# Low-rank products two at a time on two row groups, and the ternary product added between the two halves of the scores

### What is the reference?

```python
x = x + tanh(g_xattn[0]) * L0_xattn(layernorm(x), ctx, ...)      # stage 0, 16 heads
x = x + tanh(g_ffn[0])   * L0_ffn(layernorm(x), ternary, bias, act_scale)   # stage 1
x = x + tanh(g_xattn[1]) * L1_xattn(layernorm(x), ctx, ctx, ...)  # stage 2, 16 heads, one key head
x = x + tanh(g_ffn[1])   * L1_ffn(layernorm(x), W_fc, b_fc, A_fc, B_fc, ...)  # stage 3
...

def _L0_ffn_ref(x, ternary_weight, bias, act_scale):
    x_int = jnp.clip(jnp.round(x / scale), -127, 127)
    return jnp.einsum('bsi,oi->bso', x_int * scale, ternary_weight - 1.0) + bias

def qat_lora_linear(x, W, b, A, B):            # W 1024x256 or 256x1024, rank 16
    base = jnp.einsum('bsi,oi->bso', x, fake_quant_weight(W)) + b
    lora = jnp.einsum('bsr,or->bso', jnp.einsum('bsi,ri->bsr', x, A), B)
    return base + 2.0 * lora
```

### What was edited?

The 8 parts are done as 4 pairs, at the ends of the steps k = 2 to 5. The factors A and B are loaded twice, to partitions 0 to 15 and 32 to 47, and the two products of a pair are issued in turn from the two copies, into banks 6 and 7. ScalarE keeps a pair with one copy of 1024 columns. The weighing of the values in stage 0, which uses bank 7, waits for that copy. VectorE adds the ternary product between the first and the second half of the scores where the step has scores.

```diff
...
         gate3T, gate_b4 = tiled(weight(7, "gate3T"), KT), weight(7, "gate_b4")
 
         wide = sb("wide", [P, max(FT * D + 2 * (D + F), EXPERT)])
-        quant, lora_3 = [wide[:, j * FT * D:(j + 1) * FT * D] for j in range(2)], wide[0:R, FT * D:FT * D + 2 * (D + F)]
-        afc, bfcT, aproj, bprojT = [lora_3[:, a:b] for a, b in ((0, D), (D, D + F), (D + F, D + 2 * F), (D + 2 * F, 2 * D + 2 * F))]
+        quant, lora_3 = [wide[:, j * FT * D:(j + 1) * FT * D] for j in range(2)], [
+            wide[32 * j:32 * j + R, FT * D:FT * D + 2 * (D + F)] for j in range(2)]
+        afc, bfcT, aproj, bprojT = [[rows[:, a:b] for rows in lora_3] for a, b in (
+            (0, D), (D, D + F), (D + F, D + 2 * F), (D + 2 * F, 2 * D + 2 * F))]
 
         ternT_b = tiled(ternT.rearrange("p k n -> p (k n)").bitcast(bf16)[:, 0:SQUARE], KT)
         ident_b = sb("ident_b", [P, P], bf16)
...
-            wait(pe, S["lora_kept"], shown(k - 2, LORA_PARTS))
+            wait(pe, S["lora_kept"], shown(k - 2, LORA_PAIRS))
...
             load_weights(1)
             load_weights(2)
             load_weights(3)
-            sp.dma_start(lora_3, A["lora_3"]).then_inc(w_loaded[3], 16)
+            for rows in lora_3:
+                sp.dma_start(rows, A["lora_3"]).then_inc(w_loaded[3], 16)
             for st in range(4, STAGES):
                 load_weights(st)
             sp.dma_start(raw_mask, A["mask"]).then_inc(w_loaded[6], 16)
...
-        def lora_part(pe, k):
+        def lora_pair(pe, k):
             i = k - 2
-            if not 0 <= i < LORA_PARTS:
+            if not 0 <= i < LORA_PAIRS:
                 return
             if i == 0:
                 weights_in(pe, 3)
             wait(pe, S["lora_kept"], i)
             pe.wait_ge(S["v_ready"], projected_by(k))
+            pe.wait_ge(S["oT_ready"], k)
             wait(pe, S["tern_added"], shown(k - 2))
-            if i < KT * F // SB:
-                k, c = divmod(i, F // SB)
-                last = pe.matmul(ps[:, 6, :], afc[:, k * P:(k + 1) * P], bfcT[:, c * SB:(c + 1) * SB],
-                                 start=True, stop=True)
-            else:
-                for j in range(SB // D):
-                    t = (i - KT * F // SB) * (SB // D) + j
-                    last = pe.matmul(ps[:, 6, j * D:(j + 1) * D], aproj[:, t * P:(t + 1) * P], bprojT,
-                                     start=True, stop=True)
-            last.then_inc(S["lora_done"], 1)
+            for n in range(SB // D):
+                for j in range(2):
+                    part = 2 * i + j
+                    if part < KT * F // SB:
+                        t, c = divmod(part, F // SB)
+                        if n == 0:
+                            pe.matmul(ps[:, 6 + j, :], afc[j][:, t * P:(t + 1) * P], bfcT[j][:, c * SB:(c + 1) * SB],
+                                      start=True, stop=True).then_inc(S["lora_done"], 1)
+                    else:
+                        t = (part - KT * F // SB) * (SB // D) + n
+                        last = pe.matmul(ps[:, 6 + j, n * D:(n + 1) * D], aproj[j][:, t * P:(t + 1) * P], bprojT[j],
+                                         start=True, stop=True)
+                        if n == SB // D - 1:
+                            last.then_inc(S["lora_done"], 1)
         def keep_lora(act, k):
             i = k - 2
-            if not 0 <= i < LORA_PARTS:
+            if not 0 <= i < LORA_PAIRS:
                 return
-            act.wait_ge(S["lora_done"], i + 1)
-            act.mul(lora_sum[:, i * SB:(i + 1) * SB], ps[:, 6, :], 2.0).then_inc(S["lora_kept"], 1)
-
-        VALUE_BIAS_AT = LORA_PARTS + 2
+            act.wait_ge(S["lora_done"], 2 * i + 2)
+            act.mul(lora_sum[:, 2 * i * SB:2 * (i + 1) * SB], ps[:, 6:8, :].rearrange("p g n -> p (g n)"), 2.0)\
+               .then_inc(S["lora_kept"], 1)
+
+        VALUE_BIAS_AT = NB + 2
         def value_bias(pe):
             pe.wait_ge(S["v_ready"], projected_by(VALUE_BIAS_AT))
             pe.wait_ge(S["tern_added"], shown(VALUE_BIAS_AT - 2))
-            pe.wait_ge(S["lora_kept"], LORA_PARTS)
+            pe.wait_ge(S["lora_kept"], LORA_PAIRS)
             for i, st in enumerate((4, 6)):
                 weights_in(pe, st)
                 for k in range(KT):
...
                 pe.wait_ge(S["pT_ready"], 2 * M(b) + 2)
                 pe.wait_ge(S["v_ready"], N(b) + 1)
                 wait(pe, S["oT_ready"], N(b))
+                if a == 0:
+                    wait(pe, S["lora_kept"], shown(b - 1, LORA_PAIRS))
                 for h in range(H):
                     last = pe.matmul(ps[VW * (h % 4):VW * (h % 4 + 1), 7, h // 4 * P:(h // 4 + 1) * P],
                                      v1[:, s, h, :], probsT[:, place(h) * P:(place(h) + 1) * P], start=True, stop=True)
...
                             dve.wait_ge(S["nm_ready"], 2 * b + half + 1)
                         dve.tensor_tensor(exps[:, half * 8 * P:(half + 1) * 8 * P].rearrange("p (i n) -> p i n", n=P),
                                           scores, bc(most, P, 2), ALU.subtract).then_inc(S["less_ready"], 1)
-                beside = a == 0 or a == 1 and b >= 0
-                k = b if a == 0 else b + NB + 1
-                if beside:
+                        if beside and half == 0:
+                            tern_add(dve, k)
+                if beside and not exists(b):
                     tern_add(dve, k)
                 if exists(b - 1):
                     normalise(b - 1, o)
...
```

More of the change, by code:

```diff
@@ L255, in flamingo_program @@
         out_stored = sem("out_stored")
-        W_LOADS = {0: 1, 1: 2, 2: 1, 3: 2, 4: 1, 5: 1, 6: 2, 7: 1}
+        W_LOADS = {0: 1, 1: 2, 2: 1, 3: 3, 4: 1, 5: 1, 6: 2, 7: 1}
         def weights_in(eng, st):
@@ L351, in flamingo_program @@
         LORA_PARTS = (KT * F + FT * D) // SB
+        LORA_PAIRS = LORA_PARTS // 2
         def shown(k, n=NB):
@@ L591, in finish_weights @@
             else:
-                pool.wait_ge(S["lora_kept"], LORA_PARTS)
+                pool.wait_ge(S["lora_kept"], LORA_PAIRS)
                 n = LORA_PARTS // 2 * SB
                 pool.tensor_tensor(w, w, lora_sum[:, j * n:(j + 1) * n], ALU.add).then_inc(S["quant_ready"], 1)
-        def lora_part(pe, k):
+        def lora_pair(pe, k):
             i = k - 2
-            if not 0 <= i < LORA_PARTS:
+            if not 0 <= i < LORA_PAIRS:
                 return
@@ L846, in step @@
                     tern_turn(pe, k)
-                    lora_part(pe, k)
+                    lora_pair(pe, k)
                     if k == VALUE_BIAS_AT:
@@ L934, in step @@
                 o = 1 - s
+                beside = a == 0 or a == 1 and b >= 0
+                k = b if a == 0 else b + NB + 1
                 if a == 0 and b == 1:
```

### What did one profiled run look like?

How to read it: one execution, slowest core, us unless ns; L and a number is a source line. 1 busy time by engine, 2 the same in 40 slices (tenths; PEclk the granted TensorE clock), 3 DMA queues, 4 the chain that set the end, 5 groups by cost and what they waited for, 6 DMA issues and landing times.

```text
span 776.8 us, 16148 instructions; the slowest of 8 cores (772.6 to 776.8 us)
## 1 busy us (share of the span) xinstructions
PE 640.2 (82%) x6506; PEld 458.9 (59%) x6506; DVE 407.1 (52%) x949; ACT 276.4 (36%) x517; POOL 235.0 (30%) x339
## 2 busy tenths in 40 slices
PE   6999986998986999899999766899975995666554
PEld 5777764786863658777877544687754542222223
DVE  2788872577865112676767387467664141111112
ACT  1536351344552222455544212365552221111110
POOL 2174635404934112344434023001111532111121
PEclk9999996599986999999999889899997696655778
DMA  8960000000030000000000087000003999999991
GB/s 213 328 225 3 1 2 0 1 2 1 2 109 1 0 1 0 2 2 3 2 3 2 3 273 269 1 2 1 2 1 119 273 326 351 349 348 343 343 329 62
DMA packets 12040, 83.48 MB, mean 107 GB/s; under 512 B 3376, under 2 KB 4784, under 8 KB 7344
## 3 DMA queue, kind: packets, MB, share of 16 engines
q1 hardware_dynamic: 8096, 80.48, 31.1%
q0 software_dynamic: 2560, 1.06, 0.6%
q10 hardware_dynamic: 1312, 0.92, 0.5%
HBM read 79.82 MB, written 1.05 MB: 104 GB/s over the span
## 4 chain that ended last, share of the span: by engine, by line
PE 53%; DMA 17%; issue 11%; DVE 9%; ACT 6%; POOL 3%; SPq 0%; DVEq 0%; POOLq 0%; ACTq 0%
DMA weights_early<-in_experts 10%; DMA expert_slot<-in_experts 6%; PE ps L759 5%; PE ps L711 4%; PE ps L1089 4%; PE ps L1650 4%; PE ps L1661 4%; PE ps L767 3%; PE ps L777 2%; PE ps L755 2%; PE ps L1117 2%; PE ps L804 2%; PE ps L1035 2%; ACT wide L1210 2%; PE ps L1863 2%
## 5 line engine op out<-in xcount | busy, mean ns | idle before, releaser
L301 POOL TENSOR_TENSOR veps<-mv,const 128x1 f32<-128x1 f32 x56 | 12.6, 224 | 236.4 <-DVE mv L296 228.8
L947 DVE TENSOR_REDUCE nm<-ps 128x8 f32<-128x1024 f32 x48 | 58.5, 1219 | 29.8 <-PE ps L759 29.5
L1964 DVE COPY o_part<-ps 128x256 f32<-128x256 f32 x32 | 13.6, 425 | 115.5 <-PE ps L1882 108.1
L1831 POOL DMA_DIRECT2D o_all<-o_part x64 | 32.1, 506 | 121.1 <-DVE o_part L1964 121.1
L759 PEld LDWEIGHTS ps<-kT,qm 32*128 32x128 f32 x768 | 49.4, 196 | 21.7 <-issue 21.7
L952 DVE TENSOR_TENSOR probs<-ps,nm 128x1024 f32<-128x1024 f32 x48 | 58.8, 1224 | 1.7
L759 PE MATMUL ps<-kT,qm 32*128 32x128 f32 x768 | 58.9, 294 | 0.0
L767 PE MATMUL ps<-const,probs 128*128 128x128 f32 x384 | 53.1, 284 | 3.5 <-ACT probs L865 3.4
L865 ACT ACTIVATE probs<-probs 128x1024 f32<-128x1024 f32 x48 | 49.6, 1056 | 12.1 <-DVE probs L952 11.9
L915 ACT COPY probs<-ps 128x1024 f32<-128x1024 f32 x48 | 47.6, 1031 | 6.7 <-PE ps L767 6.5
L767 PEld LDWEIGHTS ps<-const,probs 128*128 128x128 f32 x384 | 45.7, 147 | 7.3 <-ACT probs L865 5.9
(11 more groups left out here) (264 smaller groups left out, 1437.1 us busy)
## 6 DMA issues: line engine op xcount, KB each, us to landing
weights_early<-in_experts SPq DMA_DIRECT2D x12, 2048.0 KB, 28.0
expert_slot<-in_experts SPq DMA_DIRECT2D x8, 2048.0 KB, 41.8
wide<-in_experts SPq DMA_DIRECT2D x3, 2048.0 KB, 33.4
weights_mid<-in_experts SPq DMA_DIRECT2D x3, 2048.0 KB, 36.2
after_slot<-in_experts SPq DMA_DIRECT2D x3, 2048.0 KB, 40.0
groups_slot<-in_experts SPq DMA_DIRECT2D x3, 2048.0 KB, 43.4
weights_early<-in_weights SPq DMA_DIRECT2D x1, 2377.5 KB, 27.7
weights_early<-in_weights SPq DMA_DIRECT2D x1, 2180.0 KB, 18.6
```

The costliest lines, as they stand in the source:

```text
L947: dve.tensor_reduce(most, scores, AX.X, ALU.max).then_inc(S["max_done"], 1)
L1831: eng.dma_start(o_all[CT * t + e:CT * t + e + 1, :, :], o_part[CT * t:CT * t + NB, i:i + 1, :])\
```

### How long did it take before?

| what | value |
|---|---|
| median of 3 runs | 781.18 us (777.62 to 781.34) |
| profiled execution | 778.65 us, span 776.8 us on the slowest core |
| cores | 772.6 to 776.8 us, mean granted clock 0.882 to 0.901 |
| busy share of the span | PE 82%, DVE 52%, ACT 36%, POOL 30% |
| chain that ended last | PE 53%, DMA 17%, issue 11%, DVE 9%, ACT 6%, POOL 3% |

### What happened to the run time?

New time over old: 0.9926, so faster.

The changed kernel takes 0.9926 of the time before, with a 95% interval of 0.9903 to 0.995: 775.05 us median against 781.18 us. That is 5.8 us by the ratio. 777.0 us was forecast, with 773.5 to 781.5 us as the range. For the kernel before such spans exist only from the later executions that were measured beside the first experiments, and there it is 775.8 us, so the mean core gained 7.8 us. In those later executions the kernel before also took about 1 us longer than in the first ones (782.0 us against 781.0 us, both means), so beside the 7.8 us stand 6.8 us of time, not 5.8.

A forecast was written before the change was run, and what follows sets the result against it. From 25 to 190 us TensorE bounds most steps; VectorE is nearly full in steps 4 and 5. Terms: 0.3 + 4.0 + 1.1 = 5.4 us, or 3.4; 4.2 taken, so 777.0 us, range 773.5 to 781.5.

The forecast's parts named there:

- the clock came back at a fixed time: Steps 7 and 8: clock returns at a fixed time, not after fixed work; 4.0 us shrink to 2.0, sum to 3.4.
- Steps 2 to 5: Ends of these steps: a pair on two row groups takes what one part takes, about 1.2 us; no gain or loss.
- The moved add brings 0.3 us in these steps: In steps 4 and 5 the values' projection no longer waits 0.81 us for the ternary product; 0.3 us gained together.
- Step 6: Loses its part, 1.1 us, but TensorE then waits 3.18 us for GpSimd's quantised tokens; only that wait grows.
- Steps 7 and 8: At the lower clock each loses a part of 2.07 us, TensorE goes on without a wait; gain 2 x 2.0 us.
- step 9: Back at full clock, this step loses its part; gain 1.1 us.
- The fear that a longer wait before 120 us lowers the clock earlier: Strongest opposite case: 16-row pairs do not overlap and the longer wait brings the low clock earlier; gain eaten, 783 us.

The follow-up runs named there:

- the first experiments: The earliest follow-up runs, beginning with the changed kernel with the ternary product added after both halves again: 0.9936 of the time before.

### Why was the prediction right, and where its sum was off?

The direction and the range were right; the size was forecast as 4.2 us and came out as 5.8. The terms had summed to 5.4 us, and to 3.4 if the clock came back at a fixed time; the 4.2 were a choice between them. That choice leaned the wrong way: the clock came back earlier, and the mean core gained 7.8 us. So part of the nearness is luck.

**The main cause is the loss of the four 16-row products at the ends of steps 6 to 9**, two of which took 2.07 us each at the lower clock. With such products put back there alone, the kernel took 1.0009 of the time before (interval 0.9985 to 1.0032). With only the position of the ternary add changed it took 0.9995. With only the pairing changed it took 0.9936 (0.9895 to 0.9977), 5.4 us less on the mean core.

**Steps 2 to 5 neither gain nor lose by the pairs: right.** It was argued from score products that overlap on two row groups. A pair takes 1.13 us, as one part of 16 rows did; with both of its products on one row group it takes 1.98 us. The Trainium skill, in "TensorE: Matmul & The Clock Gate", section "Why this matters for your kernels", states that matmuls of few rows run at the same time when they lie in distinct groups of 32 partitions; the trace agrees, by these two numbers.

**The moved add brings 0.3 us in these steps: wrong in sign there.** The wait of 0.81 us before the values' projection did go, but VectorE was the limit there, and steps 4 and 5 grew from 13.8 us to 14.1 and 14.2. The add pushes the second half's small operation on the maxima back until it falls on GpSimd's addition of the ternary bias to x (0.73 us), and it takes 0.65 us instead of 0.23. That the add's place is the cause is shown: with it moved alone the two steps took 14.1 and 14.2 us, with it put back 13.8 each. That the two engines are in each other's way is read from rows that overlap: in both steps the small operation starts 0.1 us after GpSimd's and ends with it, at 76.95 against 76.92 us in one of them. No run took GpSimd's operation away. The Trainium skill, in "SBUF — State Buffer", section "Who interferes with whom", says that a VectorE `tensor_scalar` can enter a two-port mode if its operands allow it, that it then contends with GpSimd for the port pair they share, and that the second to issue is blocked; the trace is in keeping with it, with 76.30 us for the start on VectorE against 76.19 on GpSimd. Over the whole kernel the moved add is no loss, for a reason that was not looked for. Alone it left the time as it was and took 1.0 us off the mean core. On top of the pairs it took off 2.4 us (770.4 to 768.0), of which the difference between the measurements, about 1 us, can be a part.

**Step 6 gains 1.1 us that only lengthen the wait for GpSimd's tokens: right.** The time from the addition of the sixth attention output to x to that of the seventh, which holds the end of step 6, fell from 12.6 to 11.5 us. The wait before the tokens of step 7 are turned was 3.2 to 3.6 us on the eight cores and is 4.2 to 5.0 us now, 1.2 us longer on the mean.

**Steps 7 and 8 give 4.0 us and step 9 gives 1.1: too small for the whole change.** This is the term of the sum that was mis-sized. The stretch that holds the three, from the seventh of these additions to the ninth, fell from 47.0 to 40.4 us on the mean core, though it holds the wait that grew by 1.2; without that growth it fell by 7.8 us, against the 5.1 forecast. With only the pairing changed it fell to 42.7 us, which is 5.4 us without the growth of the wait (1.1 us there), close to the forecast. I had priced each part by its own duration at the clock it ran at, and as the alternative I let the clock come back at a fixed time, which would have given less. It came back earlier: from 128 to 154 us the granted clock was 0.57 to 0.67 before and 0.67 to 1.00 after, and between 100 and 200 us it was at the lower level for 26.5 us before and 15.4 us after on the mean core. One 16-row part at the end of step 8 alone, 2.07 us long, brought the mean core from 768.0 to 774.1 us. In its profiled execution six cores had a clock of 0.58 to 0.67 in that stretch. An equally wide part of 128 rows, on other data, in the same place left the mean core at 768.5 us and the clock at 0.86 to 1.00. The Trainium skill, in "TensorE: Matmul & The Clock Gate", section "What's actually happening", says that the clock follows how busy TensorE has been. By that rule the two parts would have acted alike, since they kept TensorE busy for 2.07 and 1.91 us. They did not, by the two executions that there are of the full-height part, and here the measurement decides; that the rows are the reason, and not the data, is not shown.

**The fear that a longer wait before 120 us lowers the clock earlier** did not come true: the wait grew by 1.2 us, and the low clock still began between 118 and 124 us on all cores. Where stage 0 was made 3.0 us slower, by putting both products of each pair on one row group, it began at 121.7 to 123.8 us.

**Less reached the time than the cores gained.** Against the same executions of the kernel before, the mean core gained 7.8 us and the time 6.8. The clock comes back on some cores at once and on others late (1.00 on two cores, 0.67 to 0.69 on three), and the time is that of the last core.

What stays open is how the gain divides between the products' own time and the clock: the cores of one execution differ by more than the two do. What the moved add does to the clock behind it is open too.

### What carries over to other kernels?

In a stretch where the clock is low, take a small product's own duration as the least that it costs. Here two products of 16 rows, 2 us in all, cost 6 us on the mean core, and an equally wide pair of 128 rows next to nothing. Products of few rows go better where TensorE is otherwise well used, and in pairs on two row groups a second one came free (1.13 us for a pair, 1.12 us for one part). Before moving an operation of VectorE to fill another engine's wait, look whether VectorE itself is the limit there and what GpSimd does at the new place. A profiled execution is one draw of the clock: where kernels differ by a few us, compare the mean of the cores over many executions.

### What did the runs show of the hardware?

- With one part of 16 rows at the end of step 8 the clock stayed low on six of eight cores (granted clock 0.58 to 0.67 from 128 to 154 us), and the mean core took 6.1 us more; with one of 128 rows and the same columns, on other data, the clock was 0.86 to 1.00 and the mean core took 0.5 us more.
- The cost of such parts does not add up: one at the end of step 8 cost the mean core 6.1 us, four at the ends of steps 6 to 9 cost 7.1 us.
- Making stage 0 slower can give time back. With both products of each pair on one row group, stage 0 took 3.0 us more up to the seventh of its additions, and the stretch behind it 2.7 us less, at a clock of 0.96 to 0.99 on six cores. Why the clock is higher there was not tried. The moved add goes the same way beside the pairs: 0.7 us more in steps 4 and 5, and 2.3 us less in that stretch (42.7 to 40.4).
- The clock's return differs between cores that run the same program in the same execution: 0.67 on one core, 1.00 on another. It differs as much between the changed kernel and the one with the pairs alone, which have the same products there: 0.83 and 0.74 on the mean of the cores.
